# A graph network kernel: 202 edge chunks for 204, copies between two-input operations of a sort, and merged products in the weighted one-hot packs

**Profiler page.** The page is one execution under the profiler, slowest core; times in us unless marked ns, Lnnn a source line. Parts: engine busy times, 40 slices in busy tenths (PEclk is TensorE's granted clock), DMA queues, the critical chain, the costliest instruction groups (busy, mean ns, idle before and its releaser), DMA issues.

```text
span 3124.3 us, 44132 instructions
## 1 busy us (share of the span) xinstructions
PE 1943.1 (62%) x15844; PEld 1413.8 (45%) x15844; DVE 2440.3 (78%) x4881; ACT 679.9 (22%) x1235; POOL 1262.7 (40%) x1042
## 2 busy tenths in 40 slices
PE   6400799999979763333333333333276699989992
PEld 5300455555546432332332333233245577778772
DVE  7999655243899848877888888888644999999995
ACT  3100444201027311111111111111022233334330
POOL 0000300330003017777777777777571000008993
PEclk9755799998889855555555555555568799999996
DMA  1000221132211015555555555455610000000001
GB/s 45 0 0 19 89 84 74 44 130 108 114 72 43 7 44 141 153 150 153 147 148 152 147 149 155 143 149 148 152 46 3 1 2 2 2 2 23 2 2 42
DMA packets 158413, 241.37 MB, mean 77 GB/s; under 512 B 68578, under 2 KB 85620, under 8 KB 155821
## 3 DMA queue, kind: packets, MB, share of 16 engines
q10 hardware_dynamic: 59328, 108.03, 10.9%
q0 software_dynamic: 32832, 60.12, 8.3%
q1 hardware_dynamic: 66093, 71.03, 6.8%
HBM read 154.90 MB, written 84.17 MB: 77 GB/s over the span
## 4 chain that ended last, share of the span: by engine, by line
DVE 30%; POOL 28%; PE 24%; issue 12%; DMA 5%; ACT 1%; POOLq 0%; SPq 0%; ACTq 0%; DVEq 0%
POOL shared L600 20%; POOL T L627 8%; PE bank L767 6%; DVE R L1839 6%; PE bank L886 4%; DVE sort_memory L1430 3%; PE bank L770 3%; DVE sort_memory L1431 3%; DVE R L1835 3%; DMA shared<-table,idx 2%; PE bank L743 2%; DVE R L1833 2%; DMA idx<-m_dram 2%; PE bank L683 1%; PE bank L685 1%
## 5 line engine op out<-in xcount | busy, mean ns | idle before, releaser
L600 POOL DMA_INDIRECT shared<-table,idx x816 | 823.9, 1010 | 408.9 <-issue 239.9
L850 PE MATMUL bank<-ident,shared 128*128 128x128 f32 x816 | 227.4, 434 | 680.1 <-DMA shared<-table,idx 680.1
L627 POOL DMA_INDIRECT T<-row_scan,last_row x50 | 277.3, 5547 | 758.5 <-DMA row_scan<-T 743.8
L850 PEld LDWEIGHTS bank<-ident,shared 128*128 128x128 f32 x816 | 145.8, 217 | 761.4 <-DMA shared<-table,idx 756.7
L1625 DVE TENSOR_TENSOR_SCAN shared<-shared,bank 128x512 f32<-128x512 f32 x204 | 261.1, 1280 | 190.9 <-PE bank L850 119.9
L1839 DVE TENSOR_TENSOR R<-R,doubled_memory 99x456 bf16<-99x456 bf16 x1050 | 402.9, 539 | 0.0
L1024 PE MATMUL bank<-shared,R 128*128 128x216 f32 (+1 forms) x1500 | 343.5, 359 | 0.0
L1197 ACT ACTIVATE shared<-bank 128x512 f32<-128x512 f32 x204 | 121.8, 597 | 962.8 <-PE bank L858 960.7
L1017 PE MATMUL bank<-R 99*128 99x75 bf16 x6300 | 282.2, 201 | 59.6 <-issue 32.6
L1017 PEld LDWEIGHTS bank<-R 99*128 99x128 bf16 x6300 | 253.5, 99 | 131.6 <-issue 109.5
L1290 ACT ACTIVATE shared<-bank 128x450 f32<-128x450 f32 x350 | 196.8, 563 | 358.7 <-PE bank L1017 358.6
(11 more groups left out here) (351 smaller groups left out, 2847.0 us busy)
## 6 DMA issues: line engine op xcount, KB each, us to landing
shared<-restart_max ACTq DMA_DIRECT2D x208, 256.0 KB, 3.6
scan<-shared ACTq DMA_DIRECT2D x204, 256.0 KB, 3.3
shared<-count_dram SPq DMA_DIRECT2D x10, 2812.5 KB, 9.8
count_dram<-shared SPq DMA_DIRECT2D x7, 2812.5 KB, 8.5
shared<-table,idx POOLq DMA_INDIRECT x816, 3.3
idx<-m_dram SPq DMA_DIRECT2D x204, 2.0 KB
T<-keep_rows SPq DMA_DIRECT2D x2, 1575.0 KB, 6.9
row_scan<-T SPq DMA_DIRECT2D x12, 256.0 KB, 3.1
```

The costliest lines, as they stand in the source:

```text
L600: pool.indirect_dma_start(rows[:, s, j, :], None, table_dram, bass.IndirectOffsetOnAxis(ap=idx[s][:, j:j + 1], axis=0))\
L627: pool.indirect_dma_start(whole_rows[:, t, :], None, row_scan, bass.IndirectOffsetOnAxis(ap=last_row[:, t:t + 1], axis=0))\
L850: mm = pe.transpose(bank[s][:, j:512:4], rows[:, s, j, :], ident[:, :])
```

**Old kernel.**

| what | value |
|---|---|
| median of 3 runs | 3126.37 us |
| the profiled execution's own time | 3126.14 us |
| its span | 3124.3 us |
| VectorE busy | 2440.3 us (78%) |
| TensorE busy | 1943.1 us (62%) |
| GpSimd busy | 1262.7 us (40%) |
| ScalarE busy | 679.9 us (22%) |
| gathers of edge rows | 816, from 1156.8 to 2228.2 us |
| packs of the weighted stage | 350, from about 2450 to 3050 us |

**Computes.**

```
x = _layernorm(x + L0(x, edges))            # complex weights, 2 layers, sum over the neighbours
x = _layernorm(x + L1(x, edges))            # GCN: normalized segment sum
x = _layernorm(x + L2(x, edges))            # max of h[src] - h[dst] per node, then linear, norm, FFN, norm
x = _layernorm(x + L3(x, edges, edge_weight))

# L2:  seg_max = segment_max(h[src] - h[dst], dst)
# L3:  degree = segment_sum(edge_weight + loops, row) + 1
#      norm = degree[row]**-0.5 * ew * degree[col]**-0.5
#      out = segment_sum((x @ W)[col] * norm[:, None], row)
```

**Change tried.** The edge stage handles 202 chunks: the last round has 2 slots, in all queues. The sort is spread over 196 of them, so that the last 8 have no exchange. In an exchange with loads the instructions are put in another order. In the weighted stage the first set of weights is turned and split ahead of the FFN, four packs are built ahead of the table, the doubled values are laid out by pack (five ScalarE instructions for one), and the three products are one instruction.

```diff
+LAST_SLOTS = -(-E // 512) - (ROUNDS - 1) * SLOTS
+FREE_CHUNKS = 8
-BETWEEN = [[... (sum(WORK[:j]) - DONE) * CHUNKS // (sum(WORK) - DONE) == c]
+BETWEEN = [[... (sum(WORK[:j]) - DONE) * (CHUNKS - FREE_CHUNKS) // (sum(WORK) - DONE) == c]
...
# gathers; the list loads, the turns, the stores and the scans likewise
-                with pool.Fori(1, ROUNDS) as i:
+                with pool.Fori(1, ROUNDS - 1) as i:
                     round_of_gathers(i)
+                round_of_gathers(ROUNDS - 1, slots=LAST_SLOTS)
...
# exchange across partitions
                     across(keys[cur], other_key, s - 10)
+                    step(dve.scalar_tensor_tensor(keys[new][:, :], other_key, -1.0, keys[cur][:, :], ALU.mult, ALU.min))
                     if with_loads:
                         across(loads[0], other_load, s - 10)
-                    step(dve.scalar_tensor_tensor(keys[new][:, :], other_key, -1.0, keys[cur][:, :], ALU.mult, ALU.min))
-                    if with_loads:
                         step(dve.tensor_tensor(above[:, :], keys[cur][:, :], keys[new][:, :], ALU.is_gt))
                         step(dve.copy_predicated(loads[0], above[:, :], other_load))
...
# exchange within a partition, with loads: min, max, is_gt, copy, masked, masked
# becomes is_gt, copy, masked, min, masked, max
                     dve.wait_ge(dve_step, steps[0])
-                    step(dve.copy_predicated(w_lo, swap, w_hi))
+                    dve.copy_predicated(w_lo, swap, w_hi).then_inc(dve_step, 1)
+                    dve.tensor_tensor(new_lo, lo, hi, ALU.min).then_inc(dve_step, 1)
+                    steps[0] += 2
+                    dve.wait_ge(dve_step, steps[0])
                     dve.copy_predicated(w_hi, swap, kept).then_inc(dve_step, 1)
-                    steps[0] += 1
+                    dve.tensor_tensor(new_hi, lo, hi, ALU.max).then_inc(dve_step, 1)
+                    steps[0] += 2
...
# VectorE, weighted stage
+            split_weights(0)
             take_add("f", R1, R2)
...
-                for k in range(3):
-                    dve.tensor_tensor(pairs(code[:, k, :, :]), pairs(found), values(of_own[:, 2 + k, own, :], CW), ALU.mult)\
-                        .then_inc(wcode_ready[n % WRING], 1)
+                shape = (CE, 3, PACK, CW // 2, 2)
+                dve.tensor_tensor(code[0:CE, :, :, :].rearrange("p k c (f two) -> p k c f two", two=2),
+                                  found[0:CE, :, :].rearrange("p (o c) (f two) -> p o c f two", o=1, two=2).to_broadcast(shape),
+                                  of_pack[:, 2:5, :, :].rearrange("p k c (o two) -> p k c o two", o=1).to_broadcast(shape),
+                                  ALU.mult).then_inc(wcode_ready[n % WRING], 1)
...
+            dve.wait_ge(wdoubled_ready, 5)
+            for n in range(WRING):
+                weighted_one_hots(0, n)
+            take_table("rows3", nv[:, DINV, :])
+            split_weights(1)
```

More of the change, by code:

```diff
@@ L82 @@
 DONE = sum(WORK[:SORTED_FIRST])
-BETWEEN = [[j for j in range(SORTED_FIRST, len(STAGES)) if (sum(WORK[:j]) - DONE) * CHUNKS // (sum(WORK) - DONE) == c]
+FREE_CHUNKS = 8
+BETWEEN = [[j for j in range(SORTED_FIRST, len(STAGES)) if (sum(WORK[:j]) - DONE) * (CHUNKS - FREE_CHUNKS) // (sum(WORK) - DONE) == c]
            for c in range(CHUNKS)]
@@ L128, in gnn_kernel @@
         table_dram = dram("table_0", [NP, P])
-        scan_dram = dram("scan_0", [CHUNKS * 512, P])
+        scan_dram = dram("scan_0", [-(-E // 512) * 512, P])
         turned_dram = [[dram(f"{k}_dram{i}", [CE, CHUNKS0], BF16) for k in ("low", "code")] for i in range(2)]
@@ L272, in gnn_kernel @@
         assert KIND_AT[1] + 5 * HALF <= 6 * SF
-        doubled_weighted = [doubled_memory[:, i, :].rearrange("p (k c two) -> p k c two", k=5, two=2) for i in range(2)]
+        doubled_weighted = [doubled_memory[:, i, :].rearrange("p (n k c two) -> p n k c two", n=WP, k=5, two=2) for i in range(2)]
         WLOW, WCODE = PACK * P, PACK * CW
@@ L303, in gnn_kernel @@
         ajobs += [("yT", g) for g in range(G)]
+        ajobs += [("w0", j) for j in range(-(-MT // 4))]
         ajobs += [("ffn1", g, c) for g in range(G) for c in range(FFN // P)]
-        ajobs += [(k, j) for k in ("w0", "w1") for j in range(-(-MT // 4))]
+        ajobs += [("w1", j) for j in range(-(-MT // 4))]
         ajobs += [("xT3", g) for g in range(G)]
@@ L312, in gnn_kernel, with rounds_of @@
         VJ = {k: i for i, k in enumerate(vjobs)}
+        def rounds_of(s):
+            return ROUNDS if s < LAST_SLOTS else ROUNDS - 1
         def tiles(g):
@@ L512, in _, with round_of_lists @@
             by_chunk = m_dram[0:CHUNKS * 512].rearrange("(c p j) -> c p j", p=P, j=4)
-            def round_of_lists(i, first=False):
-                for s in range(SLOTS):
+            def round_of_lists(i, first=False, slots=SLOTS):
+                for s in range(slots):
                     if not first:
@@ L522, in _ @@
             round_of_lists(0, first=True)
-            with sp.Fori(1, ROUNDS) as i:
+            with sp.Fori(1, ROUNDS - 1) as i:
                 round_of_lists(i)
+            round_of_lists(ROUNDS - 1, slots=LAST_SLOTS)
             sp.wait_ge(list_ready, 4)
@@ L590, in edge_gathers, with round_of_gathers @@
                 pool.wait_ge(table_stored, 16 * G)
-                def round_of_gathers(i, first=False):
-                    for s in range(SLOTS):
+                def round_of_gathers(i, first=False, slots=SLOTS):
+                    for s in range(slots):
                         pool.wait_ge(idx_landed[s], i * 16 + 16)
@@ L604, in edge_gathers @@
                 round_of_gathers(0, first=True)
-                with pool.Fori(1, ROUNDS) as i:
+                with pool.Fori(1, ROUNDS - 1) as i:
                     round_of_gathers(i)
+                round_of_gathers(ROUNDS - 1, slots=LAST_SLOTS)
                 for s in range(SLOTS):
-                    pool.wait_ge(stored[s], 16 * ROUNDS)
+                    pool.wait_ge(stored[s], 16 * rounds_of(s))
                 pool.wait_ge(ends_ready, 1)
@@ L869, in edge_chunks @@
                     turn_back(1 if s >= LAG else 0, (s - LAG) % SLOTS, s < LAG)
-                with pe.Fori(2, ROUNDS) as i:
+                with pe.Fori(2, ROUNDS - 1) as i:
                     for s in range(SLOTS):
@@ L873, in edge_chunks @@
                         turn_back(i if s >= LAG else i - 1, (s - LAG) % SLOTS)
-                for s in range(SLOTS - LAG, SLOTS):
+                for s in range(LAST_SLOTS):
+                    turn(ROUNDS - 1, s)
+                    turn_back(ROUNDS - 2, (s - LAG) % SLOTS)
+                for s in range(SLOTS - LAG + LAST_SLOTS, SLOTS):
+                    turn_back(ROUNDS - 2, s)
+                for s in range(LAST_SLOTS):
                     turn_back(ROUNDS - 1, s)
                 for s in range(SLOTS):
-                    pe.wait_ge(evac[s], ROUNDS)
+                    pe.wait_ge(evac[s], rounds_of(s))
             turn_tiles("xT1", x_tile, a_bank, a_ready, x_next, 0 * G)
@@ L977, in hidden, with turn_weights @@
                         .then_inc(a_ready, 1)
+            def turn_weights(name, source, landed_sem, landed_at):
+                pe.wait_ge(landed_sem, landed_at)
+                for j in range(-(-MT // 4)):
+                    b = a_bank((name, j))
+                    for t in range(4 * j, min(4 * j + 4, MT)):
+                        mm = pe.transpose(b[0:CE, (t % 4) * MP:(t % 4 + 1) * MP], source[0:MP, t * CE:(t + 1) * CE],
+                                          ident[0:MP, 0:MP])
+                    mm.then_inc(a_ready, 1)
+            turn_weights("w0", weights_stage[0], whole_weights_loaded, 16)
             pe.wait_ge(loaded["ffn"], 32)
@@ L992, in _ @@
                 mm.then_inc(v_ready, 1)
[L994 to L1003, removed]
             turn_weights("w1", weights_stage[1], window_weights_landed, 16 * MT * CR)
@@ L1011, in weighted_build @@
                 pe.wait_ge(wlow_ready[n % WRING], n // WRING + 1)
-                pe.wait_ge(wcode_ready[n % WRING], 3 * (n // WRING) + 3)
+                pe.wait_ge(wcode_ready[n % WRING], n // WRING + 1)
                 if n >= CBANKS:
@@ L1188, in edge_chunks, with round_of_rows @@
                     run_starts(s, s)
-                def round_of_rows(i, first=False):
-                    for s in range(SLOTS):
+                def round_of_rows(i, first=False, slots=SLOTS, following=SLOTS):
+                    for s in range(slots):
                         act.wait_ge(back[s], i + 1)
-                        run_starts(s, i * SLOTS + (SLOTS + s))
+                        if s < following:
+                            run_starts(s, i * SLOTS + (SLOTS + s))
                         if not first:
@@ L1202, in edge_chunks @@
                 round_of_rows(0, first=True)
-                with act.Fori(1, ROUNDS) as i:
+                with act.Fori(1, ROUNDS - 2) as i:
                     round_of_rows(i)
```

(54 more changed lines are left out.)

**Forecast.** GpSimd's gather issue was taken to bound the edge stage and VectorE the weighted stage. Savings of 10 + 5 + 5 + 35 + 5 = 60 us gave 3066 us, range 3035 to 3095.

**Outcome.** New time over old: 0.9855, so faster.

The changed kernel takes 3075.94 us (median of 4 runs, 3073.03 to 3080.33) where the kernel before took 3121.72 us beside it (3116.47 to 3126.82). The ratio is 0.9855, with a 95% interval of 0.9828 to 0.9881: 46 us or 1.45% less, clear of the scatter but under 2%. The profiled span is 3071.0 us. The change leaves six of the 202 chunks without an exchange: of the last 8 places of the sort, two belong to the chunks that are no longer there.

What follows compares the result with a forecast made beforehand.

Steps and rivals of the forecast that it cites:

- Eight gathers fewer: Edge stage: 202 chunks need 808 gathers instead of 816, each 1.01 + 0.30 us on GpSimd, saving 10 us.
- The new order of the sort's exchanges: Edge stage: copies moved between two-input VectorE operations separate little; of 57 us of gather delays, 5 us gained.
- The last exchanges out of the way: End of edge stage: the last exchanges leave GpSimd's 25.13 us wait for the stores, gaining 5 us.
- The merged product: Weighted stage: merging three products saves 0.14 us a pack, 49 us over 350; TensorE allows 40 at most, 35 counted.
- Weights split early and four packs ahead: Weighted stage: first weights split earlier in VectorE's idle time, and four packs built ahead, together give 5 us.
- The way to slower: Weighted stage: merged product loses double rate, 1.5 us instead of 0.92; 350 packs lose 200 us, 3300 us; slower 0.05.

**Why the prediction was right in its total and wrong in three steps.**

The forecast was 3066 us, 60 us less, within 3035 to 3095; the measured 3075.94 us lies inside. That it lies so near is partly luck, since two wrong steps nearly cancelled. The chances are another matter: 0.88 was put on faster and 0.07 on the same. The kernel is faster beyond its scatter, but by 1.45% (the forecast itself was 1.9%); if less than 2% counts as the same, the 0.88 was put on the wrong side. The main cause of the gain is the merged product: three instructions of 456 columns in the 350 packs of the last stage became one of 1368. With the three instructions back, and all else changed, the kernel took 3119.69 us, as much as before, and the stage 46.5 us more.

- **Eight gathers fewer, 10 us.** Right. A gather and its issue take 1.31 us on the mean, and 808 were made in place of 816. In the kernel with the old order of the exchanges within a partition and the rest changed, whose mean gather is 1.010 us as before, first to last gather took 1060.9 us for 1071.4.
- **The new order of the sort's exchanges, 5 us gained.** This step had the wrong sign: the order costs about 20 us. It was argued that a held gather gets through in the gap before the next operation with two SBUF inputs, so that copies between such operations separate little. The first half holds for the sort. What was missed is the other side: where three short operations in a row often hold only one gather, the same three with copies between them can hold three, one each (read from the traces: about 54 us of delay over all gathers before, 74 after). With the order within a partition put back in the changed kernel it took 3056.27 us instead of 3075.94, and the mean gather fell from 1.036 to 1.010 us; with that order alone put into the kernel before, it took 1.0062 of its time and the mean gather rose to 1.033 us. So the largest single fault of the change hides inside its gain. The order across partitions does nothing: with it put back the kernel took 3075.15 us.
- **The last exchanges out of the way, 5 us.** This step blamed the exchanges for GpSimd's wait at the end of the edge stage. The wait fell by 11 us (25.13 to 14.00), but no run shows that the exchanges had a part in it: with the sort spread over the last chunks again it was 11.30 us (in a kernel that leaves out the sort's last exchange, so that none stands between its last two scans). In the trace before, that exchange did hold the last scan until 2242.34 us, but it cost ScalarE hardly anything, which was then still busy with the stores ahead: it idled 1.23 us before its last copy and 1.09 us before the one ahead. What is left of the change there is that the two empty chunks are gone. In the trace before, the scan of one of them waited 4.93 us for its restart values, and four loads of restart values for chunks past the end stood between the last stores in ScalarE's queue. That these are the 11 us is argued from the trace; no run takes them apart.
- **The merged product, 49 us on VectorE, cut to 35 by TensorE.** The cut rested on TensorE's busy share. The size on VectorE was right: 0.78 us from start to start, as 0.52 ns a column and 0.07 us an operation give, and 46.5 us in the stage. The cut was wrong. TensorE was busy 92.73 of 100 us at 1.69 us a pack, and this was read as 1.57 us of work a pack. The changed kernel runs a pack in 1.55 us with VectorE still busy all the time, and with two of the three parts of the product left out TensorE ran at 1.45 us a pack. A busy share with modelled ends is no floor: the busy time of a pack shrank when the engine was fed faster.
- **Weights split early and four packs ahead, 5 us.** 3.5 us were measured, from the last addition behind the FFN to the last pack, together with the new layout of the doubled values.
- **The way to slower: the merged product loses its double rate.** It did not happen. The Trainium skill, VectorE: DVE Perf Modes, TRN2 errata, says that the cost beyond the rate is a fixed latency per instruction; the trace agrees, since merging three saved 0.14 us, two times 0.07.

The terms as measured, -10.5, +20, -11, -46.5 and -3.5, make -51.5 us; the spans of the two profiled executions differ by 53.3, of which 3.0 lie ahead of all that was changed, and the medians by 46. The misses nearly cancelled: a loss of 20 us where a gain of 5 was expected, against 11.5 us too little for the product and 6 us too little for the end of the edge stage.

A term of some 30 us was not seen at all, as it is much the same before and after: one gather that begins in the weighted stage is held for 224.09 us before and 205.88 us after, until VectorE's last product, and 24 more follow it, for which VectorE then waits 33 us. With two of the three parts of the product left out VectorE pauses between packs, these gathers took 0.94 to 1.19 us each during the stage, and the end of the kernel was 28.6 us shorter.

**What to carry to other kernels.**

Where VectorE sets the pace with short instructions of the same kind, merge them along a broadcast dimension and price the saving by starts, not by mean durations. Where GpSimd issues gathers beside VectorE (here one each 1.25 us, beside operations of 0.67 us), keep VectorE's operations with two SBUF inputs together in short groups; spread out, each can catch a gather of its own. But look in the timeline for a gather that lasts as long as a whole stage: where VectorE never pauses, it may not get through at all, and a pause or an earlier gather may be worth more than the rest. No run here tried that by itself. To learn whether a second engine caps a gain, lighten the first engine's work in an experiment, as its busy share overstates what it needs.

**What the runs showed of the hardware.**

- In the sort, a gather held by a VectorE operation with two SBUF inputs ends 0.82 us after that operation, even where the next such operation follows at once: at 1789.82 us it took 1.30 us with two more operations right behind.
- In the weighted stage this is not so. With bf16 operations one behind the other and VectorE never idle, one gather lasted 224.09 us before and 205.88 us after, and ended 0.83 and 0.84 us after the last of them. All seven kernels in which VectorE is saturated there show such a hold, of 205.9 to 224.4 us. With VectorE busy 79.65 of 100 us, 25 gathers took 1.19 us at most. Why the sort lets a gather through between two operations and this stage does not stays open.
- Three operations of 0.67 us side by side cost the gathers less (25.6 us over the sort's exchanges within a partition) than the same three spread over 3.7 us (46.3 us), though VectorE did the same work; put back or put in alone, the order moved the kernel by about 20 us.
- TensorE's busy time fell from 1.57 us a pack, at 1.69 us a pack, to 1.45 us when it set the pace, at the same granted clock of 1.00, which is 2.4 GHz.
